# A four-window LSTM kernel: the inputs of each step packed by GpSimd into contiguous places

## The chip, the core and the metric

The kernel runs on one core of a Trainium2 chip. The metric is the device time of one execution in microseconds. The core has five engines that work side by side and meet at semaphores: TensorE (PE in the profile, its weight loads PEld), VectorE (DVE), ScalarE (ACT), GpSimd (POOL) and SyncE (SP), which starts the DMAs. Matrices lie in SBUF with 128 partitions; matrix products land in eight PSUM banks of 128 x 512 f32.

## The reference, cut to what matters

x is 128 graphs of 128 nodes with 128 features. Two residual blocks follow each other; the second ends in four LSTMs, and only these are touched here:

```
h = max(layernorm(x), 0);  x = x + spectral_gnn(h, adj)      # eigenvectors of a Laplacian, an MLP between U.T and U
h = max(layernorm(x), 0)
h = relu(adj @ (h @ Wg0 + bg0)); h = relu(adj @ (h @ Wg1 + bg1))
for p in 1, 2, 3, 4:
    nw   = 128 // p                                   # 128, 64, 42, 32 windows of p nodes in a graph
    wins = h[:, :nw * p].reshape(128 * nw, p, 128)
    last = lstm_last(Wih[p-1], Whh[p-1], bih[p-1] + bhh[p-1], wins)   # p steps, zero state
    h[:, p-1 : nw*p : p] = last                       # the last node of each window is replaced
x = x + h
```

A step is g = x_t @ Wih.T + h @ Whh.T + bias, split into i, f, g, o; c = sigmoid(f) * c + sigmoid(i) * tanh(g); h = sigmoid(o) * tanh(c).

## The kernel before, in words

Everything stays in SBUF. X (128 partitions x 16384 f32) holds the residual, H the hidden rows. In the LSTMs features lie on partitions and the free axis runs over graphs and nodes. For p of 2 and more H is read as half precision (Hv): each graph has 128 places for the high halves and 128 for the low halves of its nodes. The windows of a step are therefore a strided view, `windows(p, ...)` (L255): step, step + p, step + 2p, ... in each graph, a distance of 2p bytes between columns.

A stage per p runs a loop (`iters` of `lstm_plan`, L74) over two streams of 8 graphs at p = 3 (8 x 42 = 336 columns, 8 iterations) and of 16 graphs at p = 4 (16 x 32 = 512 columns, 4 iterations). A unit is one stream at one step; in an iteration the units follow each other by step, and within a step stream 0 comes ahead of stream 1. Each engine has its own program, written out by hand in that order, and waits for counts of semaphores:

- TensorE (L783 on, all matmuls recorded at L605): for each gate three input passes, `w_lo` x high half, `w_hi` x high half, `w_hi_small` x low half, whose right operand is the view of H; then, from step 1 on, three passes of the same kind for each gate over the contiguous hidden state of the stream (`h_slot`, "work" in the profile). Step 0 has three gates and no hidden passes, later steps four gates. Ahead of a unit's input passes it waits until ScalarE has read the stream's PSUM banks, ahead of the hidden passes until VectorE has written the hidden state (`hi_ready`, `h_ready`). A gate that is done counts `gate_psum`.
- ScalarE: the four gate activations (L580) and, when the cell state is there, its tanh (L587).
- VectorE: `cell_state` (L1272 on: three products and sums, L1282, L1284, L1286; one at step 0, L1280), then `hidden_state` (L1289 on): the product of o and tanh (L856, by way of `stt`), its high half (L1299) and its low half (L856), into `h_slot`, or at the last step into the strided places of H.
- GpSimd has nothing to do in these stages; its program ends with copies for the first block (L385). Earlier, beside VectorE's count of pivots, it splits the LSTM weights into halves (L373, L375, L376).

The tiles `normal` and `turned` (L149) serve the setup and the first layer norm, long before the LSTMs.

Of the kernel before, what the change touches and what calls it, by code (L numbers as in the profile page):

```python
# [17 lines left out]
F16 = mybir.dt.float16  # L18
# [5 lines left out]
N = 128  # L24
NB = 128
CB = 4
CW = CB * N
# [29 lines left out]
GATE_FUNC = (ACT.Sigmoid, ACT.Tanh, ACT.Sigmoid, ACT.Sigmoid)  # L57
I_, G_, F_, O_ = range(4)
LSTM_BATCHES = {1: 4, 2: 8, 3: 8, 4: 16}

# [8 lines left out]
def gates_of(step):  # L71

    return [I_, G_, F_, O_] if step > 0 else [I_, G_, O_]


def lstm_plan():

    plan, units, gates, prods = {}, 0, 0, 0
    for p in range(1, SKIPS + 1):
        iters = NB // LSTM_BATCHES[p] // 2  # L80
        per_gates = 2 * sum(len(gates_of(s)) for s in range(p))
        per_prods = 2 * (p - 1)
        plan[p] = dict(iters=iters, units0=units, gates0=gates, prods0=prods,
                       units=2 * p, gates=per_gates, prods=per_prods)
        units += iters * 2 * p
        gates += iters * per_gates
        prods += iters * per_prods
    return plan, units


PLAN, UNITS = lstm_plan()


def unit_offsets(stream, step):

    gates = sum(2 * len(gates_of(s)) for s in range(step)) + stream * len(gates_of(step))
    prods = 2 * (step - 1) + stream if step > 0 else 0
    return 2 * step + stream, gates, prods


def build_program(nc, x, adj, W1, b1, W2, b2, Wg0, bg0, Wg1, bg1, Wih, Whh, bih, bhh, out):
    with ExitStack() as ctx:
        def sb(name, shape):
            return ctx.enter_context(nc.sbuf_tensor(name, shape, F32))

        def sem(name):
            return ctx.enter_context(nc.semaphore(name))
# [38 lines left out]
        shift_index = sb("shift_index", [N, SHIFTS])  # L146
        col_index = sb("col_index", [N, N])
        work = sb("work", [N, 12 * CW])
        normal, turned = sb("normal", [N, 2 * CW]), sb("turned", [N, 2 * CW])  # L149


        taken = [0]
# [44 lines left out]
        Hv = H16.rearrange("p (b k t) -> p b k t", k=2, t=N)  # L197
# [44 lines left out]
        z_psum, z_ready, g0_psum, g0_biased, g0_ready = sem("z_psum"), sem("z_ready"), sem("g0_psum"), sem("g0_biased"), sem("g0_ready")  # L242
        g1_psum, g1_ready, mix_psum, state_ready = sem("g1_psum"), sem("g1_ready"), sem("mix_psum"), sem("state_ready")
        gate_psum, gate_ready, c_ready, tanh_ready = sem("gate_psum"), sem("gate_ready"), sem("c_ready"), sem("tanh_ready")
        h_ready, cell_prod, product_ready, hi_ready = sem("h_ready"), sem("cell_prod"), sem("product_ready"), sem("hi_ready")
        squares_ready, w_max_ready, w_max_row, w_max2_ready = sem("squares_ready"), sem("w_max_ready"), sem("w_max_row"), sem("w_max2_ready")
        w_root_ready, w_scale_ready, weights_scaled, weights_split = sem("w_root_ready"), sem("w_scale_ready"), sem("weights_scaled"), sem("weights_split")
        h_turned, result_ready = sem("h_turned"), sem("result_ready")
        GATES_AHEAD, H_AHEAD, STATES_AHEAD, X1_AHEAD = 8, 2, GROUP, GROUP

        def rows4(a):
            return a.rearrange("p (b d) -> p b d", d=N)

        def windows(p, b0, step, part):

            return Hv[:, bass.ds(b0, LSTM_BATCHES[p]), part, step:step + p * (N // p - 1) + 1:p]

        def unit(t, p):
            nb, nw = LSTM_BATCHES[p], N // p
            return t[:, 0:nb * nw].rearrange("p (b w) -> p b w", w=nw)  # L260
# [27 lines left out]
        def _(gp):  # L288
            pool = nc.gpsimd
# [44 lines left out]
            for k in range(STEPS):  # L334
                w, beta, tau = k + 1, betas[:, k:k + 1], taus[:, k:k + 1]
# [46 lines left out]
            with gp.Fori(1, GROUPS) as g:  # L382
                for j in range(GROUP):
                    gp.wait_ge(hidden_psum, g * GROUP + (j + 1 - GROUP))
                    pool.tensor_copy(ln_slot[j], H[:, bass.ds(g * (GROUP * CW) + j * CW, CW)]).then_inc(ln_slot_ready, 1)  # L385

        @block.scalar
        def _(act):
# [212 lines left out]
        def _(pe):  # L601
            T = nc.tensor

            def mm(dst, lhsT, rhs, **kw):
                return T.matmul(dst, lhsT, rhs, start=kw.get("start", True), stop=kw.get("stop", True))  # L605
# [41 lines left out]
            for k in range(STEPS + 1):  # L647
                w = k + 1
# [44 lines left out]
            with pe.Fori(0, CHUNKS // 2) as it:  # L693
# [6 lines left out]
                for i in range(2):  # L700
                    pe.wait_ge(turned_ready, it * 2 + (i + 1))
                    for b in range(CB):
                        at = (i * CB + b) * N
# [69 lines left out]
            def high_passes(dst, m, hi, first):  # L773
                mm(dst, w_lo[:, m * N:(m + 1) * N], hi, start=first, stop=False)
                return mm(dst, w_hi[:, m * N:(m + 1) * N], hi, start=False, stop=False)

            def low_pass(dst, m, lo, last):
                return mm(dst, w_hi_small[:, m * N:(m + 1) * N], lo, start=False, stop=last)

            pe.wait_ge(weights_split, 3)  # L780
            pe.wait_ge(consts, 18)
            pe.wait_ge(state_ready, GROUPS * GROUP + STATES_AHEAD)
            for p in range(1, SKIPS + 1):  # L783
                L, nb = PLAN[p], LSTM_BATCHES[p]
                if p > 1:
                    pe.wait_ge(h_ready, L['units0'] - PLAN[p - 1]['units'] + H_AHEAD)
                    pe.wait_ge(gate_ready, L['gates0'] + GATES_AHEAD - len(gates_of(p - 2)))
                with pe.Fori(0, L['iters']) as it:
                    for s in range(p):
                        for a in range(2):  # L790
                            u, g, _ = unit_offsets(a, s)
                            if s > 0:
                                read = unit_offsets(a, s - 1)[1] + len(gates_of(s - 1))
                            else:
                                read = -len(gates_of(p - 1)) if a == 0 else 0
                            pe.wait_ge(gate_ready, it * L['gates'] + (L['gates0'] + GATES_AHEAD + read))
                            for gi in gates_of(s):
                                dst = unit(bank[4 * a + gi], p)
                                if p == 1:
                                    w_in = gate_weights[:, GATE_BLOCK[gi] * N:(GATE_BLOCK[gi] + 1) * N]  # L800
                                    mm(dst, w_in, rows4(H[:, bass.ds(it * (2 * CW) + a * CW, CW)])).then_inc(gate_psum, 1)
                                else:
                                    m = (p - 2) * GATES + GATE_BLOCK[gi]
                                    x_hi, x_lo = (windows(p, it * (2 * nb) + a * nb, s, k) for k in range(2))
                                    high_passes(dst, m, x_hi, True)
                                    ins = low_pass(dst, m, x_lo, s == 0)
                                    if s == 0:
                                        ins.then_inc(gate_psum, 1)
                            if s == 0:
                                continue  # L810
                            h_hi, h_lo = (unit(h_slot[a][:, k * CW:(k + 1) * CW], p) for k in range(2))
                            pe.wait_ge(hi_ready, it * L['units'] + (L['units0'] + u - 1))
                            for n, gi in enumerate(gates_of(s)):
                                dst = unit(bank[4 * a + gi], p)
                                m = (p - 2) * GATES + GATE_BLOCK[gi] + SPLIT_BLOCKS // 2
                                high_passes(dst, m, h_hi, False)
                                if n == 0:
                                    pe.wait_ge(h_ready, it * L['units'] + (L['units0'] + u - 1 + H_AHEAD))
                                low_pass(dst, m, h_lo, True).then_inc(gate_psum, 1)
# [22 lines left out]
        def _(dve):  # L842
# [427 lines left out]
            for p in range(1, SKIPS + 1):  # L1270
                L, nb = PLAN[p], LSTM_BATCHES[p]
                with dve.Fori(0, L['iters']) as it:  # L1272
# [72 lines left out]
```

## Time and profile before

| what | us |
|---|---|
| median of 3 runs | 1502.79 (1502.63 to 1502.92) |
| the profiled execution | 1503.14 |
| its span, first to last instruction | 1501.1 |
| TensorE busy | 1256.4 (84% of the span) |
| VectorE busy | 1127.2 (75%) |
| ScalarE busy | 767.2 (51%) |
| GpSimd busy | 169.7 (11%) |

The profile is one execution, recorded on the chip. Busy times are sums over an engine's instructions; ends of matmuls are modelled, so the distance between the starts of two of them tells more than their length. The chain of waits goes back from the last instruction, at each step to what released it. A line such as L605 can be that of a helper, so groups are told apart by what they write and read. In a timeline equal neighbours are merged (x12), and brackets give the engine's idle time ahead of an instruction and the engine that ended it.

### The profile page before, as it was taken

To read this page: it belongs to the slowest core of one execution; us is meant where nothing else is said; L and a number is where in the kernel's file an instruction comes from. 1 tells how busy PE (TensorE), PEld (TensorE's weight loads), DVE (VectorE), ACT (ScalarE), POOL (GpSimd) and SP (SyncE) were. 2 spreads that over 40 slices of the span, in tenths; PEclk is the share of its full clock that TensorE was granted. 3 is DMA by queue.
4 is the path that set the end of the run, shared out by engine and by line. 5 is a ranking of instruction groups with operands and counts; after the bars stand their busy time and mean duration, and the time that the engine had idled before them with its cause. 6 is when DMAs were issued, how large, how long until landed. Compare 5 with 4: busy or idle time off the path is not lost.

```text
span 1501.1 us, 22976 instructions
## 1 busy us (share of the span) xinstructions
PE 1256.4 (84%) x5526; PEld 785.5 (52%) x5526; DVE 1127.2 (75%) x4562; ACT 767.2 (51%) x2031; POOL 169.7 (11%) x477
## 2 busy tenths in 40 slices
PE   5888887776436651599999999999999999999987
PEld 4666666666425541478788543333455543233235
DVE  6888888888999998488765688777777774554554
ACT  2344444445426650022677787777766664454430
POOL 4333333334400000111000000000000000000000
PEclk9999999999996665599999999999999999999995
DMA  8100000000000000000000000000000000000006
GB/s 246 44 1 1 1 1 1 1 1 1 1 0 0 0 1 0 0 0 0 1 0 0 0 0 0 0 0 0 1 0 0 0 0 0 0 0 0 0 28 196
DMA packets 23032, 19.86 MB, mean 13 GB/s; under 512 B 788, under 2 KB 17848, under 8 KB 22968
## 3 DMA queue, kind: packets, MB, share of 16 engines
q1 hardware_dynamic: 22968, 19.22, 4.5%
q14 instruction: 50, 0.41, 0.1%
q8 instruction: 14, 0.23, 0.1%
HBM read 10.83 MB, written 8.39 MB: 13 GB/s over the span
## 4 chain that ended last, share of the span: by engine, by line
PE 52%; DVE 33%; ACT 8%; issue 5%; DVEq 0%; ACTq 0%; POOL 0%; POOLq 0%
PE bank L605 52%; DVE work L856 12%; ACT work L580 5%; DVE step_cols L856 3%; DVE step_cols L963 2%; DVE work L1030 2%; ACT work L453 2%; DVE work L1032 2%; DVE work L955 1%; DVE work L1092 1%; ACT work L587 1%; DVE work L1280 1%; DVE work L958 1%; ACT step_cols L456 1%; DVE work L1090 1%
## 5 line engine op out<-in xcount | busy, mean ns | idle before, releaser
L605 PE MATMUL bank<-H,split_weights 128*128 x1224 | 371.5, 460 | 9.5 <-ACT work L580 7.4
L605 PE MATMUL bank<-work 128*128 128x1 f32 (+46 forms) x1050 | 294.1, 412 | 76.3 <-DVE work L856 52.5
L856 DVE SCALAR_TENSOR_TENSOR work<-work 128x12 f32<-128x12 f32 (+4 forms) x864 | 266.5, 339 | 76.7 <-ACT work L587 72.2
L580 ACT ACTIVATE work<-bank,bias_cols,sign_tmp 128x512 f32<-128x512 f32 (+1 forms) x408 | 259.5, 710 | 124.2 <-PE bank L605 124.0
L605 PEld LDWEIGHTS bank<-work 128*128 128x128 f32 x1050 | 244.1, 321 | 128.2 <-DVE work L856 114.3
L605 PEld LDWEIGHTS bank<-H,split_weights 128*128 128x128 f16 x1224 | 124.8, 103 | 228.0 <-issue 120.6
L605 PE MATMUL bank<-work,split_weights 128*128 128x512 f16 (+1 forms) x864 | 171.8, 347 | 0.8 <-DVE work L1299 0.7
L605 PEld LDWEIGHTS bank<-work,split_weights 128*128 128x128 f16 x864 | 84.4, 99 | 93.2 <-issue 16.1
L587 ACT ACTIVATE work<-work 128x512 f32<-128x512 f32 (+1 forms) x144 | 83.1, 581 | 96.8 <-DVE work L1286 60.5
L1282 DVE TENSOR_TENSOR work<-work 128x512 f32<-128x512 f32 (+1 forms) x72 | 43.8, 608 | 93.7 <-ACT work L580 93.7
L453 ACT COPY work<-bank 128x128 f32<-128x128 f32 (+63 forms) x127 | 27.1, 213 | 156.2 <-PE bank L605 156.2
L856 DVE SCALAR_TENSOR_TENSOR work<-work,step_cols 128x1 int32<-128x1 int32 x252 | 56.2, 223 | 51.7 <-ACT step_cols L456 47.0
L605 PE MATMUL bank<-H,gate_weights 128*128 x192 | 85.1, 597 | 1.4 <-ACT H L553 1.1
L525 ACT ACTIVATE work<-bank,bias_cols 128x512 f32<-128x512 f32 x32 | 22.0, 687 | 106.6 <-PE bank L605 106.6
L697 PE MATMUL bank<-ident,normal 128*128 128x128 f32 x128 | 32.0, 400 | 44.4 <-ACT normal L506 44.4
L856 DVE SCALAR_TENSOR_TENSOR H<-H,work 128x512 f32 (+1 forms) x72 | 56.4, 783 | 10.9 <-DVE H L1299 3.5
L605 PEld LDWEIGHTS bank<-H,gate_weights 128*128 128x128 f32 x192 | 35.6, 190 | 50.2 <-issue 50.2
L458 ACT ACTIVATE step_cols<-below,work 128x1 f32<-128x1 f32 x126 | 37.1, 294 | 48.0 <-DVE work L950 48.0
L605 PE MATMUL bank<-adj_T,work 128*128 128x128 f32 x512 | 59.5, 276 | 2.0 <-ACT work L539 2.0
L338 POOL TENSOR_SCALAR late_cols<-work 128x1 f32<-128x1 f32 x126 | 37.0, 293 | 204.9 <-DVE work L856 204.8
L605 PEld LDWEIGHTS bank<-adj_T,work 128*128 128x128 f32 x512 | 58.1, 192 | 3.4 <-ACT work L539 3.4
L580 ACT ACTIVATE work<-bank,bias_cols 128x512 f32<-128x512 f32 x96 | 57.9, 689 | 1.4 <-PE bank L605 1.2
(298 smaller groups left out, 1951.8 us busy)
## 6 DMA issues: line engine op xcount, KB each, us to landing
out_dram<-X SPq DMA_DIRECT2D x32, 256.0 KB, 2.3
w<-in_L_gnn_W_dram SPq DMA_DIRECT2D x2, 64.0 KB
wg<-in_L_gnn_Wg_dram SPq DMA_DIRECT2D x2, 64.0 KB
X<-in_x_dram SPq DMA_DIRECT2D x8, 0.5 KB, 10.9
adj_s<-in_adj_dram SPq DMA_DIRECT2D x1, 64.0 KB, 1.9
bias_rows<-in_L_gnn_b_dram SPq DMA_DIRECT2D x2, 0.5 KB
bias_rows<-in_L_gnn_bg_dram SPq DMA_DIRECT2D x2, 0.5 KB
bias_rows<-in_L_gnn_bih_dram SPq DMA_DIRECT2D x1, 8.0 KB
```

Source lines behind the costliest of these rows:

```text
L338: pool.tensor_scalar(ab, A[:, w:w + 1], beta, None, ALU.mult).then_inc(ab_ready, 1)
L453: A_.copy(x_row[:, w:N + 1], bank[0][:, w:N + 1]).then_inc(row_copied, 1)
L458: A_.activation(inv_below, below[:, w:w + 1], ACT.Copy, scale=inv_sigmas[:, k:k + 1]).then_inc(inv_below_ready, 1)
L580: A_.activation(unit(gate_slot[a][gi], p), unit(bank[4 * a + gi], p), GATE_FUNC[gi], bias=bias_cols[:, c:c + 1], scale=1.0 if p == 1 else ...
L587: A_.activation(unit(tanh_slot(a, p), p), unit(c_slot[a], p), ACT.Tanh).then_inc(tanh_ready, 1)
L605: return T.matmul(dst, lhsT, rhs, start=kw.get("start", True), stop=kw.get("stop", True))
L697: last = T.transpose(bank[4 + i][:, b * N:(b + 1) * N], normal[:, (i * CB + b) * N:(i * CB + b + 1) * N], ident[:, 0:N])
L856: return D.scalar_tensor_tensor(dst, in0, scalar, in1, op0, op1)
L963: scaled_done = ops(D.tensor_scalar(y_scaled, p_colx, inv_below, ident_tiny[:, w + 1:w + 2], ALU.mult, ALU.add))
L1030: D.reciprocal(recips[:, 0:SHIFTS], pivots_v[:, k - 1, :]).then_inc(fwd_recip, 1)
L1032: D.reciprocal(recips[:, SHIFTS:2 * SHIFTS], pivots_v[:, q + 1, :]).then_inc(bwd_recip, 1)
L1282: D.tensor_tensor(i_, i_, g_, ALU.mult).then_inc(cell_prod, 1)
```

## The change

GpSimd gets a program for p = 3 and p = 4: for each unit it copies the unit's columns, high and low halves, out of the strided view of H into one slot of a packed area, in the order in which the matmuls read them, and counts `packed_ready`. TensorE waits for that count and reads the input passes' right operand from the slot. p = 3 has six slots (an iteration's units) in the joined place of `normal` and `turned`, p = 4 four slots in a new area. Ahead of a copy GpSimd waits until the stage before has written the rows, and until TensorE has finished the unit that read the slot last. p = 1 and p = 2 stay as they are, and so do all other engines' programs.

```diff
+PACK_SLOTS = {3: 6, 4: 4}
-        normal, turned = sb("normal", [N, 2 * CW]), sb("turned", [N, 2 * CW])
+        normal_turned = sb("normal_turned", [N, 4 * CW])
+        normal, turned = normal_turned[:, 0:2 * CW], normal_turned[:, 2 * CW:4 * CW]
+        pack_area = {3: normal_turned[:, :].bitcast(F16), 4: sb("pack_area", [N, 4 * CW])[:, :].bitcast(F16)}
...
+        def packed(p, i, part=None):
+            cols = LSTM_BATCHES[p] * (N // p)
+            at = i % PACK_SLOTS[p] * 2 * cols
+            if part is None:
+                return pack_area[p][:, at:at + 2 * cols]
+            return unit(pack_area[p][:, at + part * cols:at + (part + 1) * cols], p)
...
+            def pack(p, it, step, stream):                      # in GpSimd's program
+                L, prev, nb = PLAN[p], PLAN[p - 1], LSTM_BATCHES[p]
+                i = 2 * step + stream
+                if p == 4:
+                    gp.wait_ge(h_ready, it * (2 * prev['units']) + (prev['units0'] + (stream + 1) * prev['units'] + H_AHEAD))
+                else:
+                    gp.wait_ge(h_ready, it * prev['units'] + (prev['units0'] + prev['units'] - 1 + stream + H_AHEAD))
+                reader = i - PACK_SLOTS[p]
+                if reader >= 0:
+                    _, g, _ = unit_offsets(reader % 2, reader // 2)
+                    gp.wait_ge(gate_psum, it * L['gates'] + (L['gates0'] + g + len(gates_of(reader // 2))))
+                elif not isinstance(it, int):
+                    reader += 2 * p
+                    _, g, _ = unit_offsets(reader % 2, reader // 2)
+                    gp.wait_ge(gate_psum, it * L['gates'] + (L['gates0'] - L['gates'] + g + len(gates_of(reader // 2))))
+                source = Hv[:, bass.ds(it * (2 * nb) + stream * nb, nb), :, step:step + p * (N // p - 1) + 1:p]
+                target = packed(p, i).rearrange("p (k b w) -> p b k w", k=2, w=N // p)
+                pool.tensor_copy(target, source).then_inc(packed_ready, 1)
+
+            for p in PACK_SLOTS:
+                for step in range(p):
+                    for stream in range(2):
+                        pack(p, 0, step, stream)
+                with gp.Fori(1, PLAN[p]['iters']) as it:
+                    for step in range(p):
+                        for stream in range(2):
+                            pack(p, it, step, stream)
...
+            packs0 = {3: 0, 4: PLAN[3]['iters'] * 6}            # in TensorE's program
...
                             pe.wait_ge(gate_ready, it * L['gates'] + (L['gates0'] + GATES_AHEAD + read))
+                            if p in PACK_SLOTS:
+                                pe.wait_ge(packed_ready, it * (2 * p) + (packs0[p] + 2 * s + a + 1))
...
-                                    x_hi, x_lo = (windows(p, it * (2 * nb) + a * nb, s, k) for k in range(2))
+                                    if p in PACK_SLOTS:
+                                        x_hi, x_lo = (packed(p, 2 * s + a, k) for k in range(2))
+                                    else:
+                                        x_hi, x_lo = (windows(p, it * (2 * nb) + a * nb, s, k) for k in range(2))
```

## Rows read from the trace of the kernel before

**Rows 1.** Chain of waits in order of time: start us, us, engine, what, count.
```profile
1056.63 393.65 PE bank L605 x1533
```
**Rows 2.** View by stretches (p = 3, p = 4): busy us of each engine, granted clock.
```profile
1062.00:1227.00 165.00, 165.00 (x865) 85.38 (x864) 117.00 (x242) 110.84 (x211) 0.00 (x0) 1.00 0.00 0
1244.00:1440.00 196.00, 196.00 (x567) 60.73 (x566) 103.67 (x155) 89.26 (x131) 0.00 (x0) 1.00 0.00 0
```
**Rows 3.** Timeline of TensorE, p = 3 then p = 4: start us, us, tile.
```profile
1061.07 2.88 PE L605 MATMUL bank<-H,split_weights 128*128 x12
1063.78 1.88 PE L605 MATMUL bank<-work,split_weights 128*128 128x336 f16 x12
1065.49 2.90 PE L605 MATMUL bank<-H,split_weights 128*128 x12
...
1251.46 5.58 PE L605 MATMUL bank<-H,split_weights 128*128 x12
1256.86 2.77 PE L605 MATMUL bank<-work,split_weights 128*128 128x512 f16 x12
1259.47 5.58 PE L605 MATMUL bank<-H,split_weights 128*128 x12
```
**Rows 4.** Timeline of VectorE at p = 3, first instructions of units and low halves.
```profile
1144.02 0.49 DVE L1280 TENSOR_TENSOR work<-work 128x336 f32<-128x336 f32 x1
...
1161.88 0.51 DVE L1282 TENSOR_TENSOR work<-work 128x336 f32<-128x336 f32 x1 [0.29 <-ACT work L580]
...
1165.87 0.50 DVE L1280 TENSOR_TENSOR work<-work 128x336 f32<-128x336 f32 x1
...
1170.21 0.51 DVE L856 SCALAR_TENSOR_TENSOR work<-work 128x336 f16<-128x336 f16 x1
1170.64 0.50 DVE L1282 TENSOR_TENSOR work<-work 128x336 f32<-128x336 f32 x1
...
1173.56 0.51 DVE L856 SCALAR_TENSOR_TENSOR work<-work 128x336 f16<-128x336 f16 x1
```
**Rows 5.** Timeline of VectorE at p = 2, from a step-1 unit to the next iteration.
```profile
967.60 0.69 DVE L1282 TENSOR_TENSOR work<-work 128x512 f32<-128x512 f32 x1
...
970.31 0.69 DVE L856 SCALAR_TENSOR_TENSOR work<-work 128x512 f32<-128x512 f32 x1 [0.69 <-ACT work L587]
...
977.20 0.69 DVE L1280 TENSOR_TENSOR work<-work 128x512 f32<-128x512 f32 x1
```
**Rows 6.** Timeline of VectorE at p = 4, last product, two step-0 units, next iteration.
```profile
1286.02 0.69 DVE L856 SCALAR_TENSOR_TENSOR work<-work 128x512 f32<-128x512 f32 x1 [0.70 <-ACT work L587]
...
1288.88 0.73 DVE L1280 TENSOR_TENSOR work<-work 128x512 f32<-128x512 f32 x1
1290.31 0.69 DVE L856 SCALAR_TENSOR_TENSOR work<-work 128x512 f32<-128x512 f32 x1 [0.70 <-ACT work L587]
...
1292.10 0.68 DVE L1280 TENSOR_TENSOR work<-work 128x512 f32<-128x512 f32 x1
...
1345.06 0.72 DVE L1280 TENSOR_TENSOR work<-work 128x512 f32<-128x512 f32 x1
```
**Rows 7.** Groups of GpSimd's instructions: shapes, count, busy us, mean ns, idle before.
```profile
L385 POOL COPY work<-H 128x512 f32 x28 | 17.2, 613 | 51.8 <-PE bank L605 51.8
...
L308 POOL TENSOR_SCALAR ident_tiny<-ident 128x128 f32<-128x128 f32 x1 | 0.5, 540 | 0.0
```
**Rows 8.** Timelines of GpSimd and of VectorE in the same stretch, 388 to 404 us.
```profile
388.54 2.74 POOL L373 CAST split_weights<-H 128x3072 f16<-128x3072 f32 x1
...
397.32 7.96 POOL L376 TENSOR_SCALAR split_weights<-split_weights 128x3072 f16<-128x3072 f16 x1
...
388.41 2.90 DVE L856 SCALAR_TENSOR_TENSOR work<-work 128x12 f32<-128x12 f32 x2
...
391.48 12.09 DVE L856 SCALAR_TENSOR_TENSOR work<-work 128x12 f32<-128x12 f32 x2
```
**Rows 9.** Groups of VectorE's instructions at p = 4, the store of low halves.
```profile
L856 DVE SCALAR_TENSOR_TENSOR H<-H,work 128x512 f32 x6 | 7.9, 1310 | 0.9 <-DVE H L1299 0.6
```

More of the change, by code:

```diff
@@ L244, in build_program @@
         gate_psum, gate_ready, c_ready, tanh_ready = sem("gate_psum"), sem("gate_ready"), sem("c_ready"), sem("tanh_ready")
+        packed_ready = sem("packed_ready")
         h_ready, cell_prod, product_ready, hi_ready = sem("h_ready"), sem("cell_prod"), sem("product_ready"), sem("hi_ready")
```

## The prediction

> **What bounds the kernel now.** The chain of waits comes first: one piece, 1056.63 to 1450.28 us, holds nothing but TensorE [rows 1]. That is the LSTM over three nodes (p = 3) and the one over four (p = 4). The view by stretches says the same: in both stages TensorE is busy for the whole stretch at a granted clock of 1.00, VectorE for 71% and 53% [rows 2]. So here a shorter matmul counts in full, until another engine is late.
>
> The timeline of TensorE then tells what the matmuls cost. I take the distance between starts of blocks, since ends are modelled. At p = 3 twelve passes that read H start 2.71 us ahead of the next block, so 0.226 us each; twelve passes of the same 336 columns out of the contiguous hidden state take 1.71 us, 0.1425 each. At p = 4 it is 5.40 against 2.61 us for 512 columns, 0.450 against 0.2175 [rows 3]. The difference is the strided reading. Check: an iteration has at p = 3 66 passes over H (two streams, 3 + 4 + 4 gates, 3 passes) and 48 over the hidden state, 66 x 0.226 + 48 x 0.1425 = 21.8 us; VectorE's first instruction of an iteration comes back after 21.85 us [rows 4]. At p = 4, 90 x 0.450 + 72 x 0.2175 = 56.2; measured 56.18 [rows 6]. So the two stages last 8 x 21.85 + 4 x 56.18 = 174.8 + 224.7 = 399.5 us.
>
> **The change, part by part.**
>
> *Contiguous passes.* If every pass ran at the contiguous distance, an iteration would need 114 x 0.1425 = 16.2 us of TensorE at p = 3 and 162 x 0.2175 = 35.2 at p = 4, in all 8 x 16.2 + 4 x 35.2 = 271 us: 129 less. That is not the gain, because VectorE's chain is late next.
>
> *The chain that comes up.* VectorE works strictly in order: the cell state of a unit (a stream and a step), then a wait until ScalarE has its tanh, then the hidden state, then the next unit. At p = 2 this already sets the pace: from 967.60 to 977.20 the two last-step units follow each other and the only idle time ahead of the marked instruction is the 0.69 us for tanh [rows 5]. ScalarE and TensorE keep up there with 512 columns. I take the same spacing for the stages to come:
> p = 3: step 0 costs (1170.64 - 1165.87) / 2 = 2.39 us, step 1 costs 2.92 + 0.43 = 3.35 (1170.64 to 1173.56, then the distance that follows the same instruction at 1170.21), step 2 with its stores into H costs 3.99 (1161.88 to 1165.87) [rows 4]. Two streams: 19.5 us an iteration, 155.6 in all.
> p = 4: step 0 costs 3.22 (1288.88 to 1292.10). Each middle step costs 2.71 to the start of the product [rows 5] and 1.79 from there (1290.31 to 1292.10), 4.50; the last 2.71 + 2.86 (1286.02 to 1288.88) = 5.57 [rows 6]. Two streams: 35.6 an iteration, 142.3 in all.
> Together 297.9 us, 101.6 less than 399.5.
>
> *The packs.* GpSimd, idle in both stages [rows 2], issues 8 x 6 = 48 copies of 2 x 336 = 672 elements and 4 x 8 = 32 of 1024: 65,024 elements per partition. No row shows a strided half-precision copy on it. Below lies the plain copy: 613 ns for 512 elements [rows 7] and 2.74 us for 3072 [rows 8], so 0.832 ns an element and some 0.19 us fixed; a pack then takes 0.75 or 1.04 us. Above lies the only operation with a half-precision source, 7.96 us for 3072 [rows 8]; but an f32 one of that form takes 540 ns for 128 [rows 7], and a line through both has 2.52 ns an element for either type, so that price is of the form and not of the type. Stride need not cost more: TensorE's passes of four-element stride take 0.450 us for 512, 0.88 ns an element [rows 3], close to the copy's own rate. A warning is VectorE's store of the low half, which reads and writes H at that stride: 1310 ns [rows 9], where the contiguous product takes 690 [rows 5]. I take 0.832.
>
> *What the packs do to VectorE.* GpSimd itself is no bound: one pack of 1.04 us per unit of 3 to 6 us. But while GpSimd cast 3072 elements from 388.54 to 391.28, two VectorE instructions of 12 elements took 2.90 us together; the next two took 12.09, up to 403.57, behind a subtraction and the scaling that began at 397.32 [rows 8]. VectorE stood still while GpSimd read, and did not share. The Trainium skill, SBUF — State Buffer, section Who interferes with whom, says that the two share one port pair as a lock, and that a VectorE instruction with two SBUF inputs, or one in a two-port mode, is shut out while GpSimd reads. By that rule, with which the trace agrees, the whole cell chain is exposed and the gain falls by about half; without it the gain would be the 101.6 us above.
> All the chain's instructions work from SBUF, the two-input ones like the two that stood still. The reading part of all packs is 65,024 x 0.832 ns = 54.1 us. I charge all of it and not the fixed part; hiding in the tanh waits (0.55 to 0.70 us in each unit) and the fixed part (80 x 0.19 = 15 us) are left to the range. With a pack in each unit VectorE needs 3.35 + 0.56 = 3.9 us for a middle step at p = 3 and 4.50 + 0.85 = 5.35 at p = 4, against 24 x 0.1425 = 3.4 and 24 x 0.2175 = 5.2 on TensorE, which is thus no longer the bound.
>
> *The new waits.* TensorE waits for packed_ready ahead of a unit's input passes; behind it stand the hidden passes of the unit, its gates and its cell state. The pack is asked for when the unit six (p = 3) or four (p = 4) places ahead has read the slot, some 20 us earlier, so it costs nothing; were GpSimd to need over 3 us a pack, TensorE would wait for each. GpSimd's own waits have only further packs behind them. The first six packs of p = 3 fall into p = 2, the first four of p = 4 into the end of p = 3; VectorE is the pace there too, so they are in the 54.1. The shared normal and turned area, used only in the setup and the first layer norm, costs nothing.
>
> **Sum.** The profiled execution took 1503.14 us (span 1501.1 and about 2 around it), 0.35 over the median of 1502.79. 1503.14 - 101.6 + 54.1 = 1455.6; against the median 1455.
>
> **The rivals.**
> - *Packs that don't hold VectorE up:* GpSimd's reads fall into the tanh waits, or the lock spares these instructions. For it: about 0.6 us of wait in each unit. Against it: 2.90 us for two instructions of 12 elements [rows 8], and packs asked for by TensorE, with no regard to VectorE. Time: 1503.1 - 101.6 = 1402. Then TensorE's 5.2 would stand against 4.50 in the middle steps of p = 4, four units in each of four iterations: up to 16 x 0.7 = 11 us more, 1402 to 1413.
> - *Slow packs, the other side:* the strided copy costs as much an element as GpSimd's scaling held VectorE for, (403.57 - 397.32) / 3072 = 2.03 ns [rows 8]. 65,024 x 2.03 = 132 us on VectorE, so 1503.1 - 101.6 + 132 = 1534. It decides from 101.6 / 65.0 = 1.56 ns an element. For it: the 1310 ns [rows 9]. Against it: the plain copy's rate and TensorE's own 0.88. The Trainium skill, GPSIMD Engine Reference, section Performance pitfalls for Q7 kernels, has about 1.9 cycles an element for a step of up to 8 bytes and charges extra only above; at its 1.2 GHz that is an estimate of 1.58 ns, and the sum by it would be about 1504; no row here shows a kernel of that kind.
> - *The stride is not what slows the passes,* and they stay as slow from the packed place: then the stages stay bound by TensorE at 399.5 us, the packs lie beside it, 1503. The Trainium skill, SBUF — State Buffer, section Door 1: The DMA port swizzle, would have strides of up to eight half-precision elements free. The rows speak against it: the columns and weights are alike, the stride is the difference, and a pass takes 0.450 for 0.2175 us [rows 3].
>
> **How the numbers follow.** My forecast has 0.50: 1440 (a fifth of the reads hidden, and some) to 1475 (the fixed parts too). Packs that don't hold VectorE up 0.18, slow packs 0.22, of which about 0.17 lie above the point that decides, the last rival 0.03; 0.07 lies between forecast and slow packs, at 1475 to 1500. Differences under 0.2%, 3 us, can't be told from no change in this kernel: 0.04 for that, the last rival and the slow packs near 1.56 ns. Faster 0.78, slower 0.18. The range goes from 1405, inside the first rival, to 1512, where the slow packs begin to be left out.
>
> **What would show it.** Right: passes over pack_area at about 0.14 and 0.22 us, TensorE idle in both stages, the chain of waits led by VectorE; packs of about 0.75 and 1.04 us; single VectorE instructions in p = 3 and 4 stretched by up to a pack; p = 3 near 155.6 + 27 = 182 us, longer than now, and p = 4 near 170, shorter. Wrong: packs over 1.5 us, or no stretched instruction, or TensorE idle behind packed_ready.

## The result, and the profile after

The changed kernel takes 1449.37 us (1448.58 to 1450.58) against 1502.86 before on the same chip: ratio 0.9645, 95% interval 0.9628 to 0.9661. The profiled execution took 1448.58 us, its span is 1446.6. Where the 54.5 us of the span went, by the start of VectorE's first instruction of each stage:

| stretch | before | after | difference |
|---|---|---|---|
| up to p = 2 | 929.3 | 928.9 | -0.4 |
| p = 2 | 127.8 | 130.7 | +2.9 |
| p = 3 | 174.4 | 176.8 | +2.4 |
| p = 4 | 226.0 | 166.5 | -59.5 |
| transposes and stores | 43.7 | 43.8 | +0.1 |

So the whole gain comes from p = 4; at p = 3 nothing was won. The page's line of busy times, and its chain of waits by engine:

```profile
PE 1146.4 (79%) x5526; PEld 777.9 (54%) x5526; DVE 1165.2 (81%) x4562; ACT 762.7 (53%) x2031; POOL 255.9 (18%) x557
...
DVE 46%; PE 30%; ACT 12%; issue 10%; DVEq 1%; ACTq 0%; POOL 0%; POOLq 0%
```

TensorE is busy for 110 us less, VectorE for 38 us more although it has the same 4562 instructions, and the chain is led by VectorE. (In the chain, a q marks an engine's sequencer, and issue is time in which an engine waited for nothing that the profile shows.) The view by stretches, p = 3 and p = 4 (columns as in [rows 2]):

```profile
1062.00:1215.00 153.00, 125.41 (x785) 79.63 (x784) 121.17 (x220) 99.51 (x193) 40.80 (x44) 0.90 0.00 0
1240.00:1380.00 140.00, 123.28 (x538) 53.48 (x536) 116.80 (x145) 82.83 (x126) 35.25 (x26) 0.94 0.00 0
```

TensorE, full in [rows 2], is now idle for 18% and 12%; VectorE went from 71% and 53% to 79% and 83%. TensorE's timeline answers to [rows 3], p = 3 and then p = 4:

```profile
1107.60 1.87 PE L645 MATMUL bank<-normal_turned,split_weights 128*128 128x336 f16 x12
1109.31 1.87 PE L645 MATMUL bank<-work,split_weights 128*128 128x336 f16 x12
1111.02 1.87 PE L645 MATMUL bank<-normal_turned,split_weights 128*128 128x336 f16 x12
...
1290.70 2.75 PE L645 MATMUL bank<-pack_area,split_weights 128*128 128x512 f16 x12
1293.29 2.75 PE L645 MATMUL bank<-work,split_weights 128*128 128x512 f16 x12
1295.88 2.75 PE L645 MATMUL bank<-pack_area,split_weights 128*128 128x512 f16 x12
```

Twelve packed passes start 1.71 and 2.59 us ahead of the next block, 0.1425 and 0.216 us each, the same as over the hidden state. GpSimd's packs, in the view of its groups (columns as in [rows 7]):

```profile
L416 POOL COPY normal_turned<-H 128x672 f16 x42 | 37.0, 882 | 220.1 <-PE bank L645 213.3 <-DVE work L902 6.8
...
L416 POOL COPY pack_area<-H 128x1024 f16 x24 | 32.4, 1349 | 97.2 <-PE bank L645 91.9 <-DVE work L902 4.0 <-DVE H L902 1.3
```

And one pack of each stage beside VectorE in the timeline:

```profile
1107.70 0.51 DVE L1328 TENSOR_TENSOR work<-work 128x336 f32<-128x336 f32 x1
1107.94 0.89 POOL L416 COPY normal_turned<-H 128x672 f16 x1 [6.79 <-DVE work L902]
1108.22 0.97 DVE L1330 TENSOR_TENSOR work<-work 128x336 f32<-128x336 f32 x1
1109.23 0.51 DVE L1332 TENSOR_TENSOR work<-work 128x336 f32<-128x336 f32 x1
...
1290.78 0.69 DVE L1328 TENSOR_TENSOR work<-work 128x512 f32<-128x512 f32 x1
1291.03 1.45 POOL L416 COPY pack_area<-H 128x1024 f16 x1 [4.02 <-PE bank L645]
1291.38 1.65 DVE L1330 TENSOR_TENSOR work<-work 128x512 f32<-128x512 f32 x1
1293.07 0.69 DVE L1332 TENSOR_TENSOR work<-work 128x512 f32<-128x512 f32 x1
```

The instruction that meets a pack grows by 0.46 us at p = 3 and 0.96 at p = 4. It shows as longer, not as later: a reader who looks only at idle time finds nothing here.

Not every pack finds such an instruction. In each of the first six iterations of p = 3, one of the six packs falls into VectorE's wait for tanh, and the instructions around it keep their 0.51 us. And it is not only instructions with two inputs: the scaling that makes the high half (TENSOR_SCALAR, one input) can meet a pack too, and takes 1.39 instead of 0.43 us. First p = 3, then p = 4:

```profile
1100.03 0.51 DVE L1332 TENSOR_TENSOR work<-work 128x336 f32<-128x336 f32 x1
1100.13 1.02 POOL L416 COPY normal_turned<-H 128x672 f16 x1 [1.48 <-PE bank L645]
1101.08 0.51 DVE L902 SCALAR_TENSOR_TENSOR work<-work 128x336 f32<-128x336 f32 x1 [0.55 <-ACT work L627]
...
1257.70 1.17 POOL L416 COPY pack_area<-H 128x1024 f16 x1 [3.84 <-PE bank L645]
1257.77 1.39 DVE L1345 TENSOR_SCALAR work<-work 128x512 f16<-128x512 f32 x1
```

Summed over both stages, VectorE's instructions are 42.5 us longer than the same instructions in e1 below, which has hardly any packs: 36.5 us on those with two inputs, 6.0 on the scaling. In one iteration it is 2.3 us at p = 3 (the first six iterations) and 6.5 to 7.2 us at p = 4 (the first three).

An iteration of p = 3 takes 21.98 us on average of the first six intervals (21.46 to 22.62; 21.85 before), one of p = 4 42.65 (42.05 to 43.17; 56.18 before).

### The profile page after: what moved, and what is told of

It reads as the page before. It is cut to its first block, busy times and chain, and to the rows that moved or that the text cites. A ratio compares the mean times of both kernels' runs of the same rounds, so it can differ in the third digit from the quotient of the medians.

```text
span 1446.6 us, 23154 instructions
## 1 busy us (share of the span) xinstructions
PE 1146.4 (79%) x5526; PEld 777.9 (54%) x5526; DVE 1165.2 (81%) x4562; ACT 762.7 (53%) x2031; POOL 255.9 (18%) x557
## 4 chain that ended last, share of the span: by engine, by line
DVE 46%; PE 30%; ACT 12%; issue 10%; DVEq 1%; ACTq 0%; POOL 0%; POOLq 0%
PE bank L645 30%; DVE work L902 15%; ACT work L620 6%; DVE step_cols L902 3%; ACT work L627 3%; DVE work L1330 3%; DVE work L1332 3%; DVE step_cols L1009 2%; DVE work L1076 2%; DVE work L1328 2%; ACT work L493 2%; DVE work L1078 2%; DVE work L1326 1%; DVE work L1001 1%; DVE H L1345 1%
## 5 line engine op out<-in xcount | busy, mean ns | idle before, releaser
L902 DVE SCALAR_TENSOR_TENSOR work<-work 128x12 f32<-128x12 f32 (+4 forms) x864 | 276.3, 350 | 76.0 <-ACT work L627 71.5
L645 PE MATMUL bank<-work,split_weights 128*128 128x512 f16 (+1 forms) x864 | 174.6, 351 | 2.8 <-DVE work L1345 1.9
L416 POOL COPY normal_turned<-H 128x672 f16 (+1 forms) x48 | 43.2, 904 | 463.9 <-DVE H L902 243.8
L645 PE MATMUL bank<-normal_turned,split_weights 128*128 128x336 f16 x528 | 92.9, 330 | 30.6 <-ACT work L620 30.6
L645 PE MATMUL bank<-pack_area,split_weights 128*128 128x512 f16 x360 | 89.4, 401 | 17.4 <-ACT work L620 17.3
L645 PE MATMUL bank<-H,split_weights 128*128 x336 | 81.3, 393 | 9.6 <-ACT work L620 7.5
L645 PEld LDWEIGHTS bank<-normal_turned,split_weights 128*128 128x128 f16 x528 | 53.9, 105 | 63.5 <-issue 35.7
L565 ACT ACTIVATE work<-bank,bias_cols 128x512 f32<-128x512 f32 x32 | 22.1, 689 | 105.9 <-PE bank L645 105.9
L645 PEld LDWEIGHTS bank<-pack_area,split_weights 128*128 128x128 f16 x360 | 36.1, 102 | 65.9 <-issue 27.9
L737 PE MATMUL bank<-ident,normal_turned 128*128 128x128 f32 x128 | 31.7, 396 | 44.6 <-ACT normal_turned L546 44.6
L416 POOL COPY pack_area<-H 128x1024 f16 (+1 forms) x32 | 42.9, 1344 | 127.6 <-PE bank L645 122.3
L645 PEld LDWEIGHTS bank<-H,gate_weights 128*128 128x128 f32 x192 | 35.6, 190 | 50.2 <-issue 50.2
```

Of the source, the lines that this page charges most:

```text
L416: pool.tensor_copy(target, source).then_inc(packed_ready, 1)
L737: last = T.transpose(bank[4 + i][:, b * N:(b + 1) * N], normal[:, (i * CB + b) * N:(i * CB + b + 1) * N], ident[:, 0:N])
L902: return D.scalar_tensor_tensor(dst, in0, scalar, in1, op0, op1)
```

## The experiments

Two theories stand against each other. The first is that of the prediction: VectorE paces both stages, and each read of GpSimd stops it. The rival: the rest of the gain is kept back by something else, TensorE's lower clock (0.90 and 0.94 above) or its new waits. The diffs are cut: `...` stands for lines left out, and where the number of packs changes, the counts that TensorE waits for change with it.

**Only the first packs** (e1). GpSimd fills the slots once:

```diff
             for p in PACK_SLOTS:
-                (all steps and streams, then the loop over the iterations)
+                for i in range(PACK_SLOTS[p]):
+                    pack(p, 0, i // 2, i % 2)
```

> GpSimd packs only the first six units of p = 3 and the first four of p = 4; later units multiply what lies in the slots, so the output differs. TensorE's contiguous passes stay, 70 of 80 packs go. Theory (GpSimd's reads hold VectorE up, VectorE sets the pace): 1402 us by the sum of VectorE's chains, up to 1413 if TensorE is late in the middle steps of p = 4; no stretched VectorE instruction after the first packs. Rival (TensorE's clock, which falls below 1.00 in stretches of p = 3 and 4 after the change, or its new waits keep the rest of the gain back): 1440 to 1449, as with the packs.

Measured 1411.17 us, ratio to before 0.9391 (0.9376 to 0.9405). VectorE's timeline, first instructions of two iterations of p = 3, then an instruction in a middle step of p = 4:

```profile
1139.78 0.50 DVE L1321 TENSOR_TENSOR work<-work 128x336 f32<-128x336 f32 x1
...
1158.98 0.49 DVE L1321 TENSOR_TENSOR work<-work 128x336 f32<-128x336 f32 x1
...
1311.78 0.69 DVE L1323 TENSOR_TENSOR work<-work 128x512 f32<-128x512 f32 x1 [0.51 <-ACT work L615]
```

An iteration of p = 3 is 19.20 us, of p = 4 37.2 (37.18 to 37.22). The 70 packs that went cost 38.2 us. The last line shows the surplus named under the first rival: without packs VectorE waits 0.51 us for a gate, since TensorE is late in the middle steps (4.1 us of such waits in the whole stage). The time is that of the theory. But TensorE's granted clock is also higher here, 0.98 and 1.00 over the two stages against 0.90 and 0.95 after the change, and its new waits are met at once, so this run alone does not tell the theories apart. What does is VectorE after the change: its waits for gates, which a late TensorE must show up in, are 2.8 us in both stages together, its instructions 42.5 us longer.

**Packs that nobody reads** (e2). TensorE takes the strided rows again:

```diff
-                                        x_hi, x_lo = (packed(p, 2 * s + a, k) for k in range(2))
+                                        x_hi, x_lo = (windows(p, it * (2 * nb) + a * nb, s, k) for k in range(2))
```

> All packs and waits stay, but TensorE reads the strided rows of H as before. Theory: TensorE sets the pace again with 399.5 us for both stages, VectorE's stretched instructions fall into its idle time, only the six packs during p = 2 show: 1503 to 1507 us. Rival (the packs hold TensorE up as well, by its reads of SBUF or by the wait for packed_ready): 48 us and more on top of it, 1550.

Measured 1512.83 us (ratio 1.0066, 1.0051 to 1.0081), 6 us above the expectation and far below the rival's 1550. At p = 4 the iterations are as long as before (56.2 us) although VectorE's instructions are 21.9 us longer over the stage, so there they are hidden. At p = 3 an iteration takes 22.67 instead of 21.85. TensorE's timeline shows where, at the change from step 0 to step 1:

```profile
1103.99 2.88 PE L645 MATMUL bank<-H,split_weights 128*128 x12 [0.24 <-ACT work L620]
1106.86 2.14 PE L645 MATMUL bank<-work,split_weights 128*128 128x336 f16 x12
1108.84 2.88 PE L645 MATMUL bank<-H,split_weights 128*128 x12
```

It waits 0.24 us for ScalarE's reads, and the hidden block takes 1.98 us to the next instead of 1.71: there TensorE waits for the hidden state of step 0. With 2.9 us in p = 2 and the longer iterations this makes up the 10 us.

**One stage alone** (e3, e4):

```diff
-PACK_SLOTS = {3: 6, 4: 4}
+PACK_SLOTS = {4: 4}          # e3;  e4: {3: 6}
```

> Packs at p = 4 alone, p = 3 strided as before the change. Theory: at p = 3 what the packs take from VectorE eats what TensorE gains (stage 174.4 before, 176.8 after, and 2.9 more in p = 2), so without them 1449.4 - 5.3 = 1444 us, faster than the change. Rival (contiguous passes at p = 3 pay their 44 us, or a good part of them): 1465 to 1493.

> Packs at p = 3 alone, p = 4 strided as before. Theory: 1502.8 + 5 = 1508 us, slower than before the change by 0.2 to 0.5%. Rival: 1459 to 1485.

Measured: p = 4 alone 1445.27 us (ratio 0.9617, 0.9604 to 0.9630), p = 3 alone 1505.97 (1.0022, 1.0012 to 1.0031). The packs at p = 3 are a loss by themselves, a small one of 3 to 4 us that both comparisons show: without them the kernel is 4 us faster than the change. In e4 the loss lies in p = 2 (130.8 us for 127.8), where VectorE sets the pace and the first six packs fall; p = 3 itself stays at 174.6.

**Writes instead of reads** (e5). Each pack becomes a one-column copy, which carries the waits, and a memset of the slot:

```diff
-                pool.tensor_copy(target, source).then_inc(packed_ready, 1)
+                pool.tensor_copy(ln_stats[:, bass.ds(...one column of its own..., 1)], X[:, bass.ds(it * N, 1)])
+                pool.memset(packed(p, i), 0.0).then_inc(packed_ready, 1)
```

> Each pack of the change is replaced by a one-column copy and a memset of the slot: GpSimd writes as much as before but reads hardly anything, and the output differs. Theory (GpSimd's reads shut out VectorE's two-input instructions): two-input instructions keep their lengths, about 1411 us as with the first packs only, up to 1420 for the one-column copies and for the scaling instruction. Rival (any work of GpSimd on SBUF holds VectorE up, writes too): 1440 to 1449.

Measured 1406.78 us (ratio 0.9362, 0.9348 to 0.9377), below even the run with the first packs. GpSimd's timeline beside VectorE's:

```profile
1103.53 0.65 POOL L417 MEMSET normal_turned<- 128x672 f16 x1
1103.88 0.50 DVE L1331 TENSOR_TENSOR work<-work 128x336 f32<-128x336 f32 x1
1104.42 0.51 DVE L1333 TENSOR_TENSOR work<-work 128x336 f32<-128x336 f32 x1
```

The memset lasts nearly as long as a pack, yet the instruction that begins within it keeps its 0.50 us. In both stages no two-input instruction is more than 0.06 us longer than in e1. So it is GpSimd's reading that stops a two-input instruction of VectorE. The rule of the Trainium skill, SBUF — State Buffer, section Who interferes with whom, has just this difference between reading and writing, and the trace agrees. The one-input scaling is another case: twice it began 0.19 us into a memset, and both times it grew, from 0.45 to 0.76 and 0.77 us. One of the two, on GpSimd and on VectorE:

```profile
1074.47 0.65 POOL L417 MEMSET normal_turned<- 128x672 f16 x1
1074.66 0.76 DVE L1346 TENSOR_SCALAR H<-work 128x336 f32 x1 [0.17 <-DVE work L903]
```

**Every copy twice** (e6), at p = 4 alone; the first goes to a spare place, and TensorE waits for both:

```diff
+                pool.tensor_copy(spare(p, i).rearrange("p (k b w) -> p b k w", k=2, w=N // p), source).then_inc(packed_ready, 1)
                 pool.tensor_copy(target, source).then_inc(packed_ready, 1)
```

> As p = 4 alone (1445.3 us), but each copy is issued twice, the first into a spare place. Theory: the price is per copy and stands on VectorE; an iteration went from 37.2 us without packs to 42.5 with eight, 0.67 each, and 0.95 where TensorE is not late beside it: 32 x 0.67 to 32 x 0.95 more, 1467 to 1476. Rival (the copies lie mostly in VectorE's waits or TensorE is the bound at p = 4): within 8 us, 1445 to 1453.

Measured 1467.12 us (ratio 0.9767, 0.9752 to 0.9782): 32 more copies cost 21.9 us over e3, 0.68 each. The average hides two prices. VectorE's first instructions of the first two iterations of p = 4:

```profile
1233.81 1.56 DVE L1331 TENSOR_TENSOR work<-work 128x512 f32<-128x512 f32 x1
...
1283.31 0.72 DVE L1331 TENSOR_TENSOR work<-work 128x512 f32<-128x512 f32 x1
```

The first three iterations, with eight more copies each, take 49.4 us on average (48.91 to 49.76) against 42.47 in e3: 0.87 for each copy, the whole 0.85 us that its reading was charged with. The other eight copies cost next to nothing: two fall into the last iteration (39.09 us, 38.72 in e3), six into p = 3, where TensorE sets the pace in both runs (the stage is 0.3 us longer). So the price is per copy, and it is paid where VectorE sets the pace. In the changed kernel a copy of p = 4 costs (42.65 - 37.2) / 8 = 0.68; that this equals the average above is chance, for there the first copies of an iteration also cover the 1.6 us by which TensorE is late in e1.

**Two steps in one copy** (e7). At p = 4 GpSimd copies 32-bit elements, each the neighbouring nodes of two steps; TensorE reads every second half-precision column:

```diff
+                source = Hpairs[:, bass.ds(it * (2 * nb) + stream * nb, nb), :, q:q + 2 * 31 + 1:2]     # f32 view of H
+                pool.tensor_copy(pair_slot(2 * q + stream).rearrange("p (k b w) -> p b k w", k=2, w=32), source).then_inc(pairs_ready, 1)
...
+                                        x_hi, x_lo = (pair_part(s // 2 * 2 + a, k, s % 2) for k in range(2))
```

> p = 4 alone, but GpSimd copies 32-bit elements that hold the nodes of two steps, so 16 copies of 1024 elements serve the 32 units, and TensorE reads every second half-precision column. p = 3 strided. Theory (price per element of GpSimd's reads, two-element stride nearly free for TensorE as at p = 2, 0.226 against 0.2175 us a pass): an iteration of p = 4 37.2 + 4 x 0.68 + 0.8 = 40.7 against 42.5, so 7 us less than p = 4 alone: 1438 us, 1434 to 1442. Rival (price per byte, or TensorE late at 24 passes a unit): 1445 or above.

Measured 1434.29 us (ratio 0.9547, 0.9534 to 0.9560), 11 us less than with a copy for each step. GpSimd's groups and TensorE's timeline of this kernel:

```profile
L448 POOL COPY pair_area<-H 128x1024 f32 x6 | 8.2, 1364 | 56.9 <-PE bank L676 56.9
L448 POOL COPY normal_turned<-H 128x1024 f32 x6 | 8.0, 1342 | 168.6 <-PE bank L676 168.6
```

```profile
1287.67 2.87 PE L676 MATMUL bank<-pair_area,split_weights 128*128 128x512 f16 x12
1290.38 2.75 PE L676 MATMUL bank<-work,split_weights 128*128 128x512 f16 x12
1292.97 2.87 PE L676 MATMUL bank<-pair_area,split_weights 128*128 128x512 f16 x12
```

A copy of as many elements of twice the size takes the same 1.34 to 1.36 us (the shortest 1.10 us here and in the changed kernel), so the price is per element and not per byte. A pass with the two-element stride starts 2.71 / 12 = 0.226 us ahead of the next, against 0.216 contiguous. An iteration is 39.4 to 40.0 us.

**Packs only where TensorE is the later one** (e8): as e7, and at p = 3 only step 1 is packed, into two slots in the place of the tile `level_masks`:

```diff
+PACKED = {3: [2, 3]}
...
+                            if 2 * s + a in PACKED.get(p, ()):
+                                pe.wait_ge(packed_ready, it * len(PACKED[p]) + (packs0[p] + PACKED[p].index(2 * s + a) + 1))
```

> As the pairs at p = 4, and at p = 3 only the two units of step 1 of each iteration are packed, steps 0 and 2 are read strided. Theory (an iteration lasts as long as the later of the engines): VectorE 19.2 + 2 x 0.47 = 20.1, TensorE 42 x 0.226 + 72 x 0.1425 = 19.75, taken unit by unit 21.3, against 21.85 strided and about 22 packed: 4 to 13 us less than the pairs alone, 1425 to 1434. Rival (no balance: a stage costs what the all-packed or the unpacked stage costs): within 1 us of the pairs alone, 1438.

Measured 1425.84 us (ratio 0.9489, 0.9476 to 0.9502): faster than the kernel before, the change and e7. VectorE's first instructions of two iterations of p = 3, and a pack among them:

```profile
1118.28 0.49 DVE L1364 TENSOR_TENSOR work<-work 128x336 f32<-128x336 f32 x1
...
1122.58 0.75 POOL L428 COPY level_masks<-H 128x672 f16 x1 [16.20 <-PE bank L679]
1122.62 1.07 DVE L940 SCALAR_TENSOR_TENSOR work<-work 128x336 f16<-128x336 f16 x1
...
1138.65 0.49 DVE L1364 TENSOR_TENSOR work<-work 128x336 f32<-128x336 f32 x1
```

An iteration takes 20.37 us, between the sum of VectorE's units (20.1) and the sum of the later engine unit by unit (21.3), and below 21.85 strided and 21.98 packed. The kernel is 8.4 us faster than e7, so the rival without a balance falls.

## Why the prediction was right

It gave 1455; measured 1449.4. Its range, 1405 to 1512, reaches from the first rival to beyond no gain at all, so the terms tell more than the hit. Step by step:

- *TensorE bounds both stages, and the stride is what makes its passes slow:* right. Packed passes run at the contiguous distance; the rival that they stay slow is out.
- *VectorE's chain comes up at 297.9 us:* nearly. Its spacing, read at p = 2 and in the stretches that were still bound by TensorE, gave 19.45 us an iteration at p = 3 (measured without packs 19.20) and 35.6 at p = 4 (37.2). The 1.6 us missing at p = 4 are for the most part the middle steps, where TensorE's 5.2 us stand against 4.50: e1's waits for gates are 1.0 us of them in an iteration, and the rest was not traced. The prediction had them only in a rival. Eight and four iterations make 302.4, and the kernel without GpSimd's reads takes 1406.8 where the sum had 1401.5; in that run, e5, the gap lies at p = 4 (148.8 us for 142.3).
- *Packs of 0.75 and 1.04 us:* right for a pack that meets nobody (shortest 0.747 and 1.097 us), low for the mean (0.88 and 1.35), since a pack waits for VectorE as well: the one at 1107.94 can't begin to read until the instruction of 1107.70 is done. Packs of p = 3 that meet an instruction with 0.11, 0.28 and 0.36 us to go (1174.98, 1107.94 and 1111.36) take 0.75, 0.89 and 0.96 us.
- *The reads stop VectorE:* right, and shown by the stretched instructions with e1, e5 and e6. The size was too high: 54.1 us charged; 1449.4 - 1406.8 = 42.6 measured. At p = 4 the charge for a pack was right: the growth is 0.81 to 0.90 us for each of an iteration's eight packs, for 0.85 charged. Only 0.68 of it shows in the time, because the packs cover TensorE's lateness: over the pure chain of 35.6 it is (42.65 - 35.6) / 8 = 0.88. At p = 3 the charge was too high: 2.3 us of growth in an iteration are 0.38 for each of six packs, for 0.56 charged. One of the six lies in the wait for tanh and costs nothing; the prediction had left such hiding to its range. The iteration itself grew by (21.98 - 19.20) / 6 = 0.46 for each pack, for two of the six iterations hold a wait of 0.92 us for a gate besides (last section).
- *The two errors* work against each other, 5 us too little on the chain and 11 too much on the packs: that the forecast came closer than its terms is luck.
- *The new waits cost nothing:* nearly. VectorE waits for gates 2.8 us in all over both stages, and TensorE's weight loads once for a pack, as the view of the waits shows (engine, line, who ended it, us in total, times, longest):

```profile
DVE work L902 <- ACT work L627: 49.3, 81, 0.7
DVE H L1345 <- DVE work L902: 4.3, 25, 0.2
DVE work L1328 <- ACT work L620: 2.8, 4, 0.9
...
PEld bank L645 <- POOL pack_area L416: 0.6, 1, 0.6
```

- *p = 3 would end longer than before, p = 4 shorter:* right, 176.8 and 166.5 for 182 and 170. Six packs fell into p = 2, as said, and cost 2.9 us there. Of p = 4 it was six packs, not four, that came ahead of the stage; four of them follow each other in p = 3's seventh iteration, which takes 24.34 us.

## What to carry to other kernels

When an engine that is full for a whole stage gets cheaper work, add up the next engine's in-order chain from stretches where that engine already sets the pace: here it gave the new bound within about 2%. Where VectorE works back to back, a copy put on GpSimd is paid by VectorE, here with 0.38 of 0.56 us of reading at p = 3 and the whole 0.85 at p = 4; where TensorE is the bound (e2 at p = 4) it cost nothing. So it belongs only where TensorE saves more than that, and is best made in as few elements as possible. Look for the price in longer instructions, not in idle time.

## What the runs showed of the hardware that was not expected

- A half-precision moving operand costs TensorE by its stride: 0.216 us for 512 contiguous columns, 0.226 with a two-element stride (e7), 0.450 with four [rows 3]; at 336 columns 0.1425 contiguous and 0.226 with a stride of three.
- GpSimd copies with strides of 6 and 8 bytes at about the rate of a plain copy: the shortest 0.747 us for 672 elements and 1.097 for 1024, less the 0.19 us that the prediction's fit has as fixed, are 0.83 and 0.89 ns an element.
- TensorE's clock fell to its lower level of 1.2 GHz once the engine was left idle between iterations. The view by stretches of the changed kernel at p = 4, and its timeline at the start of step 1:

```profile
1270.00:1290.00 20.00, 14.48 (x54) 5.88 (x55) 16.11 (x21) 10.81 (x17) 3.66 (x3) 0.83 0.00 0
1290.00:1310.00 20.00, 20.00 (x94) 9.11 (x93) 17.54 (x23) 11.65 (x18) 5.19 (x4) 1.00 0.00 0
```

```profile
1277.64 5.30 PE L645 MATMUL bank<-pack_area,split_weights 128*128 128x512 f16 x12 [4.93 <-ACT work L620]
1278.04 0.15 PEld L645 LDWEIGHTS bank<-pack_area,split_weights 128*128 128x128 f16 x1 [0.28 <-issue]
1278.46 0.15 PEld L645 LDWEIGHTS bank<-pack_area,split_weights 128*128 128x128 f16 x1 [0.28 <-issue]
1278.89 0.15 PEld L645 LDWEIGHTS bank<-pack_area,split_weights 128*128 128x128 f16 x1 [0.28 <-issue]
```

After 4.93 us of idleness the weight loads, and so the passes, come 0.42 to 0.43 us apart, twice the 0.216; by 1290 the clock is back at 2.4 GHz. It cost little, because it falls on the first input passes of step 1, which TensorE begins while VectorE is still at step 0. What it did cost is VectorE's wait for the first gate of step 1: the two longest such waits stand right behind stretches at a granted clock of 0.57 (1122 to 1130 us) and 0.62 (1166 to 1175 us).

```profile
1130.30 0.51 DVE L1328 TENSOR_TENSOR work<-work 128x336 f32<-128x336 f32 x1 [0.92 <-ACT work L620]
...
1174.58 0.51 DVE L1328 TENSOR_TENSOR work<-work 128x336 f32<-128x336 f32 x1 [0.92 <-ACT work L620]
```

In e1, without the packs, the same stretch of p = 3 has 1.00 throughout (1130 to 1210 us; 0.91 after the change). No run changes the clock alone; an upper estimate of what the dips cost in the two stages is the 2.8 us for which VectorE waited for gates.
